# Projection tiles run whole instead of in halves, between the steps of windowed attention on eight cores

**Profile.** The page is one execution under the profiler, slowest core; times in us unless marked ns, Lnnn a source line. Parts: engine busy times, 40 slices in busy tenths (PEclk is TensorE's granted clock), DMA queues, the critical chain, the costliest instruction groups (busy, mean ns, idle before and its releaser), DMA issues.

```text
span 3404.0 us, 52839 instructions; the slowest of 8 cores (3380.6 to 3404.0 us)
## 1 busy us (share of the span) xinstructions
PE 3183.3 (94%) x16692; PEld 1538.4 (45%) x17024; DVE 2274.0 (67%) x3355; ACT 931.1 (27%) x1654; POOL 595.3 (17%) x499
## 2 busy tenths in 40 slices
PE   3889989999969999999999998999999999999986
PEld 1345555555534444444444444444444444444432
DVE  4678767666536765676666676788657766766765
ACT  2477667576501111110110110122111101101111
POOL 0222203121100000003002103523100120021034
PEclk9899999999989999999999999999999999999998
DMA  9899999987892235226325526678442372264287
GB/s 224 144 161 156 165 173 118 145 116 109 124 171 89 88 127 189 88 90 254 118 87 186 186 87 173 233 239 265 166 173 87 109 262 87 87 210 161 87 222 223
DMA packets 298331, 525.94 MB, mean 155 GB/s; under 512 B 83920, under 2 KB 231504, under 8 KB 255440
## 3 DMA queue, kind: packets, MB, share of 16 engines
q0 software_dynamic: 177552, 285.26, 37.0%
q1 hardware_dynamic: 120512, 237.27, 24.6%
HBM read 386.21 MB, written 100.66 MB: 143 GB/s over the span
## 4 chain that ended last, share of the span: by engine, by line
PE 82%; DMA 5%; SPq 4%; issue 4%; DVE 3%; ACT 2%; POOL 0%; DVEq 0%; POOLq 0%; ACTq 0%
PE bk L484 64%; PE pj L398 13%; DMA acc<-acc_scr 2%; PE pv L450 2%; PE ptp L434 2%; SPq L1214 2%; DMA x<-x 1%; SPq L1167 1%; PE scw L418 1%; DMA lnwb<-lnw 1%; DVE sc L671 0%; PE scw L419 0%; ACT p L1006 0%; DVE x L636 0%; ACT xn L973 0%
## 5 line engine op out<-in xcount | busy, mean ns | idle before, releaser
L484 PE MATMUL bk<-xb,wqd 128*128 128x512 bf16 x3009 | 699.5, 379 | 3.3
L1067 ACT ACTIVATE dh<-bk 128x512 f32<-128x512 f32 x192 | 114.5, 596 | 1386.8 <-PE bk L484 1386.7
L484 PE MATMUL bk<-xb,wp 128*128 128x512 bf16 x2006 | 479.5, 379 | 2.2
L484 PE MATMUL bk<-xb,wr 128*128 128x512 bf16 x2007 | 461.7, 379 | 3.1 <-DVE dh L801 0.9
L484 PEld LDWEIGHTS bk<-xb,wqd 128*128 128x128 bf16 x3072 | 300.6, 98 | 362.4
L484 PE MATMUL bk<-fb,wqd 128*128 128x512 bf16 x1506 | 360.5, 387 | 45.8 <-DVE acc L796 44.3
L398 PE MATMUL pj<-xn2T,wring 128*128 128x512 bf16 x1306 | 312.9, 381 | 4.2 <-DVE t L648 2.1
L484 PEld LDWEIGHTS bk<-xb,wr 128*128 128x128 bf16 x2048 | 200.3, 98 | 242.8 <-issue 1.4
L484 PEld LDWEIGHTS bk<-xb,wp 128*128 128x128 bf16 x2048 | 200.4, 98 | 241.6
L1380 POOL DMA_DIRECT2D wr<-wgu x128 | 68.7, 537 | 1292.4 <-PE bk L484 1278.2
L671 DVE TENSOR_REDUCE sc<-scw 128x1 f32<-128x640 f32 x256 | 209.1, 817 | 107.5 <-PE scw L426 97.0
(11 more groups left out here) (96 smaller groups left out, 3653.7 us busy)
## 6 DMA issues: line engine op xcount, KB each, us to landing
wr<-wgu POOLq DMA_DIRECT2D x128, 1024.0 KB, 5.0
wr<-wd POOLq DMA_DIRECT2D x64, 1024.0 KB, 5.2
acc_scr<-acc SPq DMA_DIRECT2D x56, 1024.0 KB, 5.0
acc<-acc_scr SPq DMA_DIRECT2D x56, 1024.0 KB, 7.3
wring<-wq POOLq DMA_DIRECT2D x32, 1024.0 KB, 14.9
wring<-wo POOLq DMA_DIRECT2D x32, 1024.0 KB, 13.0
x<-x SPq DMA_DIRECT2D x16, 1024.0 KB, 11.4
s_scr<-srow SPq DMA_DIRECT2D x64, 256.0 KB, 7.4
```

The lines of the kernel that those rows point to most:

```text
L484: ins = pe.matmul(ps[:], left[:, k, :], right(u, blk, k), start=(start and k == 0), stop=(k == 7), skip_group_check=True)
L1067: s.activation(dh[u % 3][:, 0, :], x_bank(u)[:], AF.Copy, bias=0.0, scale=1.0).then_inc(x1_done, 1)
```

**Starting point.**

| what | value |
|---|---|
| time, median of 3 runs | 3409.97 us (3401.3 to 3430.78) |
| profiled execution, its own time | 3405.53 us |
| its span in the profile | 3404.0 us (cores 3380.6 to 3404.0) |
| TensorE busy | 3183.3 us, 94% |
| VectorE, ScalarE, GpSimd busy | 67%, 27%, 17% |
| granted TensorE clock, mean of each core | 0.979 to 0.984 of full speed |

**Task.**

```python
xn = _layernorm(x)
# attention, s
xa = xn * rsqrt(mean(xn * xn) + 1e-6) * ln_w
q, k, v = xa @ wq, xa @ wk, xa @ wv          # 16, 4 and 4 heads of 128
q, k = _rotate(q, cos, sin), _rotate(k, cos, sin)
scores = einsum('bhnqd,bhnkd->bhnqk', qb, kb) / sqrt(128)
attn = softmax(where(valid, scores, min))    # band of 512 + own position
s = einsum('bhnqk,bhnkd->bhnqd', attn, vb) @ wo
# feed-forward, g
g = silu((silu(xn @ w_gate * s_gate) * (xn @ w_up * s_up)) @ w_down * s_down)
y = x + s * g
```

**Patch.** A step now gets whole tiles: both halves of a tile stand in one step, and both run between the scores and the P transposes. The number of tiles in each block of 64 steps and their order stay, so some steps hold 16 projection matmuls and others none. The matmuls themselves, the waits and the other engines' programs stay as they are, except that a tile is reported as finished in the step that its new place gives.

```diff
@@ step_halves
     for tiles in BESIDE:
-        n = 2 * len(tiles)
+        n = len(tiles)
         for i in range(64):
-            steps.append([(base + m // 2, m % 2) for m in range(n * i // 64, n * (i + 1) // 64)])
+            steps.append([(base + m, half) for m in range(n * i // 64, n * (i + 1) // 64)
+                          for half in range(2)])
         base += len(tiles)
@@ tensor
             if n < NS:
                 scores(n)
-            for t, half in halves[:1]:
+            for t, half in halves[:2]:
                 tile_half(t, half)
             if 0 <= n - 3 < NS:
                 p_transpose(n - 3)
-            for t, half in halves[1:]:
+            for t, half in halves[2:]:
                 tile_half(t, half)
             if 0 <= n - 4 < NS:
                 attn_v(n - 4)
```

**After the run.** New time over old: 1.0268, so slower.

With whole tiles the kernel takes 3511.72 us (median; 3504.63 to 3516.17) against 3420.38 us for the kernel before in the same set of runs. The ratio is 1.0268, with a 95% interval of 1.0206 to 1.0331.

The account below looks back on a forecast made before the run. The prediction took TensorE to bound the attention stretch. Newly empty steps cost 79 us and adjacent empty pairs about 5, less about 14 given back: +70 us, so 3480 us, range 3445 to 3510.

Parts of the forecast that it names:

- Which way, and through what: Attention steps: 113 newly empty steps expose TensorE's waits through ScalarE; slower by over 1% given 0.87.
- the ring: Every attention step: transposes need the previous step's P^T copy, next scores the exponent after it; half tiles hid these waits.
- The price of an empty step: Attention steps without projection work: about 0.7 us each, 113 x 0.7 = 79 us.
- The wait for the P^T copy: TensorE ahead of an empty step's transposes: 0.34 to 0.4 us per empty step.
- The wait for the exponent ahead of the next scores: TensorE before the next scores: about 0.2 us more per empty step, an estimate from the 0.79 us exponent behind the copy.
- The head eviction: TensorE waits for ScalarE's head eviction behind the exponent: about 0.8 us in a quarter of empty steps, 0.2 on average.
- How many meet the head eviction: Attention's empty steps: a quarter of them also wait for the head eviction.
- Adjacent empty steps: Last block of attention steps: eight pairs of adjacent empty steps add about 5 us.
- What longer steps give back: Attention: late loads and evictions get more time, returning about 14 us of long waits for the exponent and their like.
- Whole tiles hide nothing more: Attention steps with a tile: no gain from whole tiles, because the halves already hid the waits.
- The rival: Attention: only the 0.34 us wait exposed (38 us), some 25 us given back, near 3423 us; within 1% given 0.10.

**Why the prediction had the cause right and the size too small.**

The change made the kernel slower by 91 us (3511.72 against 3420.38 us, ratio 1.0268 with an interval of 1.0206 to 1.0331). The main cause, shown: in the 121 attention steps that no longer hold projection work, TensorE waits for ScalarE, which must first copy the P^T of the step before out of PSUM (0.70 us) and then take the exponent (0.79 us), and a whole tile that runs ahead of the P transposes cannot hide a copy that only begins after them. With the second half of each tile put back behind the transposes, and the 121 empty steps kept, the kernel took 3414.42 us, ratio 1.001 (0.998 to 1.0039). The forecast was 70 us slower, 3480 us in a range of 3445 to 3510.

**Which way, and through what: right.** The forecast was that 113 newly empty steps expose the ring of P^T copy, exponent and head eviction. TensorE's waits for the copy rose from 4.1 us in 10 to 41.4 us in 117 on core 5. That the ring, and not TensorE, sets the length of an empty step was shown by repeating two 128x512 matmuls in each of them: with 242 more matmuls the times were 3495.9 and 3496.4 us against 3500.0 and 3503.9 without them, and the empty step kept its 1.44 us from transposes to transposes.

**The price of an empty step: too small, and this is the step that failed.** The prediction took 0.7 us per newly empty step, 113 x 0.7 = 79 us, for all kinds together; measured it is 0.90 us on average. Read from transposes to transposes in the trace of the change, a tile step and an empty step take 6.05 us, against 2 x 2.67 = 5.34 before: that is 0.71 us for an empty step without a head eviction alone. Where the empty step also meets the head eviction the pair takes 6.82 us (median), 1.48 us more than before. By terms:

- The wait for the P^T copy was put at 0.34 to 0.4 us and is 0.50. The timeline shows 0.34 us of idle ahead of the transposes, but an empty step lasts 1.44 us where its matmuls need 0.94 (4.40 us for a step with a whole tile less 2 x 1.73 for the halves), which is 0.50. The difference of 0.16 is the tail of the matmuls before: five transposes are drawn 0.44 us long, and yet the product with V starts 0.28 us after them. Over 113 steps this is the largest single error, some 11 to 18 us.
- The wait for the exponent ahead of the next scores was estimated at 0.2 us and is 0.21. It is in no row of the waits.
- The head eviction was put at 0.8 us in a quarter of the steps and is 0.77 in 27 of 113.
- The three terms added up to 0.7 to 0.8, and the prediction took the lower end because not every empty step would meet all three. But the head eviction was already counted for a quarter alone, and the other two are met in nearly every empty step.

So the 0.7 happens to be the price of the kind without a head eviction, and the other kind was left short. The trace of before had the right price: its 8 empty steps, all of the kind with a head eviction, took 5.09 us with their neighbour (median on core 5) where 2.67 + 0.94 = 3.61 was needed, 1.48 us each, and not the 1.34 to 1.4 that the prediction's terms give for this kind.

The Trainium skill says of such traces, in Perfetto Trace Analysis, section Identifying the Most-Contended Engine, that matmul busy time is no good measure of how close TensorE is to its peak, because pipelined matmuls look smaller in the trace, and that the arithmetic done as a share of the peak and the busy share of the weight loads are to be read instead. This case agrees that the matmuls' busy time misleads, though here they are drawn longer than they hold the engine (0.44 against 0.28 us for five). On core 5 from 160 to 900 us:

```profile
160.00:900.00 740.00, 707.76 (x5591) 414.73 (x5588) 534.24 (x1044) 525.92 (x1035) 169.31 (x140) 1.00 0.97 143
```

before, and after:

```profile
160.00:900.00 740.00, 661.02 (x4943) 370.90 (x4941) 481.39 (x932) 468.00 (x928) 152.61 (x127) 0.99 0.83 131
```

The matmuls' busy time falls by 6.6%, the weight loads' by 10.6%, and the number of matmuls done in the window by 11.6%: the busy time of the matmuls hides nearly half of the loss.

**How many meet the head eviction: right.** The prediction said a quarter. By the program's order it is every empty step whose number is a multiple of 4, other than step 0, 35 of 121, and TensorE's waits for this eviction are 35 with the change. The 8 of before are all among them, so 27 of the 113 are new. Two newly empty steps, steps 0 and 2, lie ahead of the first transposes; with the measured prices the other 111 come to 84 x 0.71 + 27 x 1.48 = 100 us. The head eviction's part is a real one: with these evictions moved to VectorE, TensorE's wait for them fell from 34.3 to 10.1 us, the pair of steps from 6.82 to 6.05 us, and the times to 3491.5 and 3481.6 us.

**Adjacent empty steps: about right.** The prediction gave the eight pairs of adjacent empty steps 5 us on top. On core 5 they cost about 7 us above the two prices, most of it in two of the eight.

**What longer steps give back: something, but less than forecast.** The prediction took off 14 us, because late loads and evictions get more time, and named the long waits for the exponent. The stretch from the first to the last transposes grew on core 5 from 754.4 to 852.3 us, by 98. The empty steps in it come to 100 us and with the 7 of the pairs to 107, so about 9 us came back (an estimate, as what is left of that sum). It did not come from the exponent: TensorE's waits for it ahead of the scores went from 9.2 to 13.4 us on core 5, and from 16.1 to 41.1 us between the slowest cores of the two traces, where 27.0 us of the 41.1 are one wait that began with a late store to memory.

The sum of the prediction was +70 us and the kernel's time grew by 91, so it was 21 us short: on core 5 about 21 by the price of the empty steps (100 against 79), 2 by the pairs and 5 by what did not come back, less some 7 or 8 that came back outside the stretch of attention, as core 5's whole span grew from 3386.1 to 3475.7 us, by 90. Where these came back was not looked into. The forecast of 3480 us also started from 3410 us for the kernel before, which took 3420 beside the change; that is the other 10 of the 32 us between 3480 and 3511.7.

**Whole tiles hide nothing more: right.** The prediction held that the halves already hid the ring. A step of the kernel before takes 2.67 us with no idle time, and a whole tile saves none of it: a step with a tile that follows one takes 4.40 us, 1.73 us above it, the length of a half. The rival, that only the 0.34 us wait is exposed and that longer steps give most of the long waits back, with no slowdown that counts, is out.

**What to carry to other kernels.**

This is one kernel, but the rule that it suggests is simple. In a pipeline in which one engine does small steps in lockstep with another, the work that fills the waits should be split so that some of it stands behind each instruction whose result has to go over to the other engine and come back. How much of it a step holds mattered less here: the same uneven steps cost 91 us with that work in one piece ahead of the transposes and nothing that can be measured (ratio 1.001, 0.998 to 1.0039) with half of it behind them. And a wait is priced from the start of one instruction to the start of its successor in the next step, in a step that has it and in one that doesn't, and not from the idle time in front of one instruction.

**What the runs showed of the hardware that was not expected.**

On some cores a DMA transpose took very long to issue on the SyncE queue, and what stood behind it was issued late. On the slowest core of the change (timeline; SPq is the queue):

```profile
472.15 26.84 SPq L1168 DMA_TRANSPOSE xn2T<-xn  x1
499.08 1.30 SPq L1175 DMA_DIRECT2D s_scr<-srow  x2
...
520.01 0.69 DVE L668 COPY srow<-pj 128x512 f32<-128x512 f32 x1 [25.82 <-DMA s_scr<-srow]
```

Two stores of the output projection stood behind the transpose in the queue and were issued from 499.08 us on. VectorE, which had waited for the first of them since 494.19 to free its buffer, went on at 520.01, so that of its 25.82 us about 5 passed before the store was issued and about 20 while the store itself was on its way. Through the score maximum TensorE lost 27.0 us in one wait. The trace doesn't say how much of the store's 20 us is owed to the transpose, whose own data landed at 517.21. The longest issue of a transpose was above 16 us on 3 of 8 cores before (26.6, 18.6 and 16.7) and on 5 of 8 with the change (26.8, 24.6, 20.5, 20.1 and 19.1). Why some take so long was not tried. It isn't the cause of the slowdown: on the three cores whose longest one stayed under 14 us, the stretch of attention grew to 852.3, 852.6 and 852.7 us all the same, against 751.7 to 772.2 us over all cores before.
